# Attention block in two layers on 8 cores: two steps of scores and heads issued together, full-array work behind them

## The edit

Two steps make a block of TensorE work: scores of s and s+1, heads of s-3 and s-2, then turn of s-1, projections, values of s-1, output chunks of s, projections, turn of s ahead of the last of them, values of s, output chunks of s+1. Scores and heads of the two steps share a bank pair (the two halves of each), so the readers of a pair wait until both steps are written; the turned probabilities have two SBUF buffers. The projections, output chunks, sums and norms get new places, and ScalarE and VectorE follow the same blocks. The tail after the steps is ordered anew.

```diff
@@ -71,27 +71,36 @@
         all_units = [(kind, 1, c, None) for kind in "kq" for c in range(HCH)]
         return [all_units[0:2], all_units[2:5], all_units[5:8]][s - 5]
     half = s // 4 + 1
+    G = s // GSTEPS + 1
+    first = 4 * (half % 2) + 2 * (s % 2)
+    if 2 <= G <= LAST and s % GSTEPS == 6:
+        return [("k", G, HCH + c, None) for c in (0, 1)] if G < LAST else duo_units("k", G, 1, 0)
+    if 2 <= G <= LAST and s % GSTEPS == 7:
+        return [("q", G, c, None) for c in range(HCH)]
+    if G == 3 and s % GSTEPS < 2:
+        return [("k", 2, HCH + 2 + s % 2, None)]
     if half < HALVES - 1:
-        first = 4 * (half % 2) + 2 * (s % 2)
         return [("k" if s % 4 < 2 else "q", half // 2, c, None) for c in (first, first + 1)]
     if s in (LAST_STEP, LAST_STEP + 1):
-        return duo_units("kq"[s - LAST_STEP], LAST, 1, 0)
+        return duo_units("q", LAST, 1, 0)[s - LAST_STEP:][:1]
     if s < LAST_STEP + 6:
         n = s - LAST_STEP - 2
         return [("kq"[n // 2], LAST, HCH + 2 * (n % 2), 1)]
     return []
 
 
-def next_values(s):
-
-    return [[], [0, 1]][s] if s < 2 else [s]
+def block_values(s):
+
+    return [s] if s == 0 else [s - 1, s]
 
 
 
 FIRST_UNITS = duo_units("k", 0, 0, 0) + duo_units("q", 0, 0, 0)
 PROJ = list(FIRST_UNITS)
-for _s in range(STEPS):
-    PROJ += next_units(_s) + [("v", _v, 0, None) for _v in next_values(_s)]
+for _s in range(0, STEPS, 2):
+    PROJ += next_units(_s) + [("v", _v, 0, None) for _v in block_values(_s)[:-1]]
+    PROJ += next_units(_s + 1) + [("v", _s, 0, None)]
+PROJ.append(("v", STEPS - 1, 0, None))
 NTH = {unit: n for n, unit in enumerate(PROJ)}
...
-        _step = 2 + _c // 2 if _h == 0 else _c if _h % 2 == 0 else _c // 2 if _h < HALVES - 3 else 0
-        OUT_AT.setdefault(4 * _h + 5 + _step, []).append((_h, _c, None))
-for _s, _h, _d in ((LAST_STEP + 4, HALVES - 2, 0), (LAST_STEP + 6, HALVES - 1, 0), (LAST_STEP + 7, HALVES - 2, 1),
-                   (STEPS, HALVES - 1, 1)):
+        _step = 9 if _h == 0 else 4 * _h + 7 + (min(_c, 2) if _h % 2 == 0 else 0)
+        OUT_AT.setdefault(_step, []).append((_h, _c, None))
+for _s, _h, _d in ((LAST_STEP + 5, HALVES - 2, 0), (LAST_STEP + 7, HALVES - 1, 0), (STEPS, HALVES - 2, 1),
+                   (STEPS + 1, HALVES - 1, 1)):
...
-SUM_TURN_AT = {11: 0, 19: 1, 26: 2}
-LN_TURN_AT = {4: 2, 13: 3, 21: 4, 28: 5}
+SUM_TURN_AT = {12: 0, 20: 1, 28: 2}
+LN_TURN_AT = {4: 2, 14: 3, 22: 4, 30: 5}
...
+def heads_up_to(s):
+
+    return s + 2 if s % 2 == 1 and s < STEPS - 1 else s + 1
...
-        probsT = sb("probsT", [P, 4, P])
+        probsT = sb("probsT", [P, 2, 4, P])
...
+        def half_cols(s):
+
+            return slice(s % 2 * 4 * SEQ, (s % 2 + 1) * 4 * SEQ)
...
             def probsT_copy(s):
                 act.wait_ge(turn_full, s + 1)
-                wait(act, heads_full, s)
-                act.activation(probsT[:, :, :], turn_ps[:, :, :], ACT.Copy).then_inc(probsT_done, 1)
+                wait(act, heads_full, s - 1)
+                act.activation(probsT[:, s % 2, :, :], turn_ps[:, :, :], ACT.Copy).then_inc(probsT_done, 1)
...
             def heads_high(s):
                 half, i = half_of(s), step_of(s)[2]
-                act.wait_ge(heads_full, s + 1)
+                act.wait_ge(heads_full, heads_up_to(s))
...
             split_high("wq", HCOL, INNER, w_rest_loaded["wq"])
-            for s in range(STEPS):
+            for s in range(0, STEPS, 2):
+                first, second = next_units(s), next_units(s + 1)
+                if s >= 4:
+                    heads_high(s - 3)
+                if s in LN_TURN_AT:
+                    h_raw_out(LN_TURN_AT[s])
+                    h_high(LN_TURN_AT[s])
+                exp(s)
+                for unit in first[:1]:
+                    proj_copy(unit)
                 if s >= 2:
                     heads_high(s - 2)
-                if s in LN_TURN_AT:
-                    h_raw_out(LN_TURN_AT[s])
-                units = next_units(s)
-                for unit in units[:len(units) // 2]:
+                for unit in first[1:]:
                     proj_copy(unit)
-                exp(s)
-                if s in LN_TURN_AT:
-                    h_high(LN_TURN_AT[s])
-                for unit in units[len(units) // 2:]:
-                    proj_copy(unit)
+                exp(s + 1)
                 if s == 0:
                     split_high("wv", 0, INNER, w_loaded["wv", 0])
-                if s >= 1:
+                else:
+                    proj_copy(("v", s - 1, 0, None))
                     probsT_copy(s - 1)
-                for v in next_values(s):
-                    proj_copy(("v", v, 0, None))
-                if s + 1 in SUM_TURN_AT:
-                    sum_copy(SUM_TURN_AT[s + 1])
-                if s == STEPS - 2:
-                    sum_copy(LAST)
-
+                for unit in second:
+                    proj_copy(unit)
+                probsT_copy(s)
+                proj_copy(("v", s, 0, None))
+                if s + 2 in SUM_TURN_AT:
+                    sum_copy(SUM_TURN_AT[s + 2])
+
+            proj_copy(("v", STEPS - 1, 0, None))
+            sum_copy(LAST)
             act.activation(table_out[:, :], minus_half[:, 0:1], ACT.Gelu)
+            heads_high(STEPS - 3)
             heads_high(STEPS - 2)
             probsT_copy(STEPS - 1)
+            gelu(0, 0)
...
             def less_max(s):
-                sc = scores_ps[:, :, 0:4 * SEQ].rearrange("p r (g k) -> p r g k", k=SEQ)
+                sc = scores_ps[:, :, half_cols(s)].rearrange("p r (g k) -> p r g k", k=SEQ)
                 e = probs[:, s % 2, :, :].rearrange("p (r j) (b k) -> p r (j b) k", r=2, k=SEQ)
                 top = row_max[:, s % 2, :].rearrange("p (r g) -> p r g", r=2)
-                dve.wait_ge(scores_full, s + 1)
+                dve.wait_ge(scores_full, s // 2 * 2 + 2)
...
             def heads_low(s):
                 half, i = half_of(s), step_of(s)[2]
-                dve.wait_ge(heads_hi_done, s + 1)
+                dve.wait_ge(heads_hi_done, heads_up_to(s))
...
             split_low("wk", HCOL, INNER)
-            for s in range(STEPS):
+            for s in range(0, STEPS, 2):
                 less_max(s)
+                less_max(s + 1)
                 if s == 0:
                     h_low_part(1)
                     split_low("wq", HCOL, INNER)
                 if s in SUM_TURN_AT:
                     add_residual(SUM_TURN_AT[s])
+                    ln_stats(SUM_TURN_AT[s] + BEHIND_SUM)
+                normalise(s)
+                if s >= 4:
+                    heads_low(s - 3)
                 if s >= 2:
                     heads_low(s - 2)
-                if s in SUM_TURN_AT:
-                    ln_stats(SUM_TURN_AT[s] + BEHIND_SUM)
-                normalise(s)
-                if s == 1:
+                normalise(s + 1)
+                if s == 0:
                     ln_stats(2)
 
+            heads_low(STEPS - 3)
+            heads_low(STEPS - 2)
+            dve.wait_ge(small_loaded, 32)
             add_residual(LAST)
-            heads_low(STEPS - 2)
             ln_stats(6)
...
-                wait(pe, sub_done, s)
+                wait(pe, sub_done, s // 2 * 2)
...
-                wait(pe, heads_lo_done, s)
+                wait(pe, heads_lo_done, s if s % 2 == 1 else s - 1)
...
             for unit in FIRST_UNITS:
                 proj(unit)
-            for s in range(STEPS):
+            for s in range(0, STEPS, 2):
                 if s == 0:
                     ln_turn(1)
                 scores(s)
+                scores(s + 1)
+                if s >= 4:
+                    heads(s - 3)
                 if s >= 2:
                     heads(s - 2)
-                if s in SUM_TURN_AT:
-                    sum_turn(SUM_TURN_AT[s])
-                if s in LN_TURN_AT:
+                if s == STEPS - 2:
                     ln_turn(LN_TURN_AT[s])
-                for unit in next_units(s):
-                    proj(unit)
-                if s >= 1:
+                    proj(("v", s - 1, 0, None))
                     turn(s - 1)
-                for v in next_values(s):
-                    proj(("v", v, 0, None))
+                else:
+                    if s >= 2:
+                        turn(s - 1)
+                    if s in SUM_TURN_AT:
+                        sum_turn(SUM_TURN_AT[s])
+                    if s in LN_TURN_AT:
+                        ln_turn(LN_TURN_AT[s])
+                    for unit in next_units(s):
+                        proj(unit)
+                    if s >= 2:
+                        proj(("v", s - 1, 0, None))
                 for chunk in OUT_AT.get(s, ()):
                     output(*chunk)
-
-            sum_turn(LAST)
+                units = next_units(s + 1)
+                for unit in units[:-1]:
+                    proj(unit)
+                turn(s)
+                for unit in units[-1:]:
+                    proj(unit)
```

(92 more changed lines are left out.)

## The computation

```python
h = _ln(x, g1, be1)
x = _attn(h, h, Wq1, Wk1, Wv1, Wo1, bo1) + x
h = _ln(x, g2, be2)
x = _attn(h, context, Wq2, Wk2, Wv2, Wo2, bo2) + x
h = _ln(x, g3, be3)
y = h @ Wp + bp
a, gate = (y[..., :FF_HID], y[..., FF_HID:])
x = a * jax.nn.gelu(gate, approximate=False) @ W2 + b2 + x
...
q = (x @ Wq).reshape(b, n, HEADS, DHEAD)
k = (ctx @ Wk).reshape(b, m, HEADS, DHEAD)
v = (ctx @ Wv).reshape(b, m, HEADS, DHEAD)
sim = jnp.einsum('bihd,bjhd->bhij', q, k) * scale
attn = jax.nn.softmax(sim, axis=-1)
out = jnp.einsum('bhij,bjhd->bihd', attn, v).reshape(b, n, INNER)
return out @ Wo + bo
```

## Baseline

| | |
|---|---|
| median of 3 runs | 194.57 us (192.33 to 194.69) |
| profiled execution, its own time | 194.12 us |
| its span on the slowest core | 192.3 us (cores 186.9 to 192.3) |
| TensorE busy | 180.3 us, 94% |
| VectorE busy | 137.0 us, 71% |
| ScalarE busy | 127.2 us, 66% |
| GpSimd busy | 69.8 us, 36% |

### Profiler output for the unedited kernel

One profiled execution on the slowest core, in us unless ns is written; L12 is line 12 of the kernel. 1 busy time (PEld: TensorE's weight loads), 2 busy tenths in 40 slices (PEclk: granted clock), 3 DMA queues, 4 the chain that ended last, 5 costly groups with the idle time before them and its releaser, 6 DMA issues.

```text
span 192.3 us, 6819 instructions; the slowest of 8 cores (186.9 to 192.3 us)
## 1 busy us (share of the span) xinstructions
PE 180.3 (94%) x2884; PEld 151.9 (79%) x2884; DVE 137.0 (71%) x280; ACT 127.2 (66%) x238; POOL 69.8 (36%) x117
## 2 busy tenths in 40 slices
PE   6659999989999999999999999999998899999995
PEld 6558889867777787778777787778886789799994
DVE  0350988779747669977776798887749989764752
ACT  3066888978855577877775679777744966866350
POOL 1170169684444404475440063840005360054100
PEclk9956999999999999999999999999999999999999
DMA  5892335040000000000000000000000000000101
GB/s 104 223 301 82 109 57 209 5 114 2 3 3 0 3 3 0 3 0 3 5 3 0 3 2 3 3 3 0 3 0 3 5 3 0 3 3 0 40 20 55
DMA packets 4110, 6.67 MB, mean 35 GB/s; under 512 B 976, under 2 KB 2384, under 8 KB 4080
## 3 DMA queue, kind: packets, MB, share of 16 engines
q1 hardware_dynamic: 3648, 5.97, 11.1%
q10 hardware_dynamic: 432, 0.27, 0.6%
HBM read 5.71 MB, written 0.52 MB: 32 GB/s over the span
## 4 chain that ended last, share of the span: by engine, by line
PE 63%; DVE 11%; POOL 9%; issue 8%; DMA 4%; ACT 3%; ACTq 0%; POOLq 0%
PE proj_ps L662 12%; PE proj_ps L663 9%; PE proj_ps L664 9%; PE scores_ps L728 7%; PE turn_ps L742 4%; PE heads_ps L755 4%; DMA be_col<-in_ln_b 4%; PE heads_ps L812 4%; PE sum_ps L662 4%; PE sum_ps L664 3%; PE sum_ps L663 3%; POOL z L318 3%; POOL h_lo L325 3%; DVE row_max L562 3%; DVE probs L565 2%
## 5 line engine op out<-in xcount | busy, mean ns | idle before, releaser
L562 DVE TENSOR_REDUCE row_max<-scores_ps 128x8 f32<-128x512 f32 x32 | 22.0, 687 | 19.8 <-PE scores_ps L728 19.8
L447 ACT ACTIVATE heads_hi<-heads_ps 128x512 fp32r<-128x512 f32 x32 | 19.2, 600 | 24.4 <-PE heads_ps L755 24.3
L571 DVE TENSOR_REDUCE row_sum<-probs 128x8 f32<-128x512 f32 x32 | 21.9, 683 | 11.6 <-ACT probs L441 10.9
L728 PEld LDWEIGHTS scores_ps<-keys,queries 64*64 64x64 f32 x1024 | 17.9, 134 | 11.7 <-issue 7.1
L575 DVE TENSOR_TENSOR probs<-probs,row_inv 128x512 f32<-128x512 f32 x32 | 23.3, 728 | 1.1
L582 DVE TENSOR_TENSOR heads_lo<-heads_ps,heads_hi 128x512 fp32r<-128x512 f32 x32 | 21.8, 682 | 2.3 <-ACT heads_hi L447 2.3
L307 POOL TENSOR_TENSOR var_eps<-mean_var,eps_sb 128x2 f32<-128x2 f32 (+1 forms) x8 | 1.6, 200 | 60.1 <-DVE mean_var L540 60.1
L441 ACT ACTIVATE probs<-probs 128x512 f32<-128x512 f32 x32 | 20.1, 627 | 5.0 <-DVE probs L565 5.0
L565 DVE TENSOR_TENSOR probs<-scores_ps,row_max 128x512 f32<-128x512 f32 x32 | 22.1, 692 | 1.1
L728 PE MATMUL scores_ps<-keys,queries 64*64 64x64 f32 x1024 | 22.2, 224 | 0.6 <-ACT queries L431 0.6
L431 ACT ACTIVATE queries<-proj_ps 128x512 f32<-128x512 f32 x32 | 19.0, 594 | 5.6 <-PE proj_ps L664 5.5
(11 more groups left out here) (118 smaller groups left out, 418.1 us busy)
## 6 DMA issues: line engine op xcount, KB each, us to landing
wo_raw<-in_wo SPq DMA_DIRECT2D x2, 512.0 KB, 6.4
wq_raw<-in_wq SPq DMA_DIRECT2D x2, 256.0 KB, 7.3
wv_raw<-in_wv SPq DMA_DIRECT2D x1, 512.0 KB, 8.7
wq_raw<-in_wq SPq DMA_DIRECT2D x1, 512.0 KB, 3.9
wp_raw<-in_wp SPq DMA_DIRECT2D x1, 512.0 KB, 6.5
out_y<-xs SPq DMA_DIRECT2D x8, 64.0 KB, 1.5
c_raw<-in_ctxT SPq DMA_DIRECT2D x1, 384.0 KB, 8.6
wk_raw<-in_wk SPq DMA_DIRECT2D x1, 384.0 KB, 3.9
```

Of the source, the lines that this page charges most:

```text
L562: dve.tensor_reduce(top, sc, AX_X, ALU.max).then_inc(max_done, 1)
L571: dve.tensor_reduce(row_sum[:, s % 2, :], e, AX_X, ALU.add).then_inc(norm_sum_done, 1)
L728: mm = pe.matmul(scores_ps[c * SEQ:(c + 1) * SEQ, r, (2 * j + b) * SEQ:(2 * j + b + 1) * SEQ], queries[rows, chunk, cols], keys[rows, chun ...
```

## On the chip

Run time went up by 13.7%.

The changed kernel takes 220.59 us (219.1 to 221.45), the kernel before on the same chip 193.87 us: a ratio of 1.137, 95% interval 1.125 to 1.149. It is 26.7 us slower; 199.5 us was forecast, with 206 as the upper end.

A forecast was written before the change was run, and what follows sets the result against it. TensorE, 94% busy, was taken to bound the kernel's middle. Eleven full blocks +7 us, two with a norm perhaps 0.5 us more each, last blocks -1 to -2, summed as about +5 on 194.6: 199.5 us, range 191.5 to 206.

The forecast's parts named there:

- The saved switches: Each block: one entry to and one exit from 64x64 products saved, 0.3 us, 4 to 5 us over 16 blocks.
- The wait in the middle blocks: Steps 2 to 23: TensorE idles about 1 us at the turn, net +0.6 us per full block, +7 us.
- The reason given for it: Mid-block, the turn of s waits for ScalarE's copy of s-1's turn, its eighth activation, ending at 6.3 to 6.6 us.
- The late stage: Last blocks: few projections, latency-bound before; pairs gain or lose little, -1 to -2 us with the saved switches.
- The sum itself: Whole kernel: the terms were added to about +5 us on 194.6, giving 199.5 us.
- The strongest way to the other side: ScalarE's chain is shorter, the turn's wait vanishes, saved switches remain: 189.5 us; faster by over 2% got 0.13.

The follow-up runs named there:

- three reorderings: Changed kernel with output chunks ahead of the second turn, turned-probabilities copy early, or residual and statistics behind the division: 210.94, 221.45, 220.49 us; all together 217.26 us.

## Looking back

### Why the prediction was wrong

**The main cause.** The change issues the steps in pairs (a block is two steps, s and s+1). That starts two softmaxes at once and puts the transpose of the first step's probabilities ("the turn of s") in the middle of the block, behind a chain of maximum, subtraction, exp, sum and division on VectorE and ScalarE and behind the copy of the previous transpose. TensorE has too little independent work ahead of that transpose, because most output chunks stand behind it. The changed kernel waits at the transposes 15.4 us (7.9 for ScalarE's copy, 7.5 for VectorE's division), the kernel before 0.4 us; all listed waits of TensorE sum to 30.4 us, before to 9.5, and 4.8 us of the new ones are projections that wait for ScalarE to empty their bank. With the output chunks put ahead of the second transpose, and the parts of the heads that they need made earlier, the waits at the transposes fell to 4.2 us, those of the chunks rose from 1.8 to 5.7, and the time came to 210.9 us, from a ratio of 1.137 to 1.096. That shows about 8 of the 26.7 us as order alone; the rest of this attribution rests on the waits in the trace, and up to 6.8 us are clock, as below.

**The saved switches: right.** The prediction took 0.3 us a block for one entry to and one exit from the 64x64 products less. Scores and heads of two steps take 2.03 us instead of twice 1.10, and one entry (0.09 us above the pitch, the distance from one full-array product to the next) and most of one slow first product fall away with it: 0.3 us. The page "TensorEngine Tiling (Array Packing)" of the Trainium skill, section Key Properties, states that a change of tiling mode drains TensorE. The trace agrees as far as a start-to-start distance about 0.1 us longer at each change goes.

**The wait in the middle blocks: right in kind, low in size.** Forecast was about 1 us at the turn, net +0.6 us a block and about +8 us with the norms for steps 2 to 23. In an ordinary block (steps 10 and 11) ScalarE's copy ends 6.49 us into the block, where 6.3 to 6.6 was forecast, and TensorE stands 0.78 us at the turn (72.75 to 73.53 us). But it arrives there at 5.86 us and not at 5.4: two breaks of 0.16 and 0.18 us at projections whose bank isn't copied yet, and a product 0.1 us slower behind each, had been left out. Two steps of the kernel before with the same work would take 10.4 us (an estimate: twice 4.53 and two more output chunks of 0.70), the block takes 11.39, so it loses 1.0 us and not 0.6. Steps 2 to 23 took 117.0 us instead of 103.6, +13.5 us or 1.2 us a block. About 3.4 us of that are the blocks of steps 20 and 22, whose mean granted clock was 0.84 and 0.87 (0.16 of 10.93 us and 0.13 of 12.99 us).

**The reason given for it: too narrow.** The prediction made ScalarE's copy of the previous transpose, eighth in its queue, the thing waited for. With that copy moved to the front the kernel took 221.5 us, no less than the 220.6 us with it in place: the turn waited 11.2 us for VectorE's division instead, and projections waited longer for their banks (7.5 us for 4.8). In the ordinary block above the division ends at 72.41 and the copy at 73.38 us, a microsecond apart; in the block of steps 28 and 29, where the residual and the statistics stand ahead of the division, the copy ends at 171.39 and the division at 172.30 us. Shortening one shows the other. Of the orders tried, only the one with other work in front of the turn won time.

**The late stage: the step that failed.** The prediction held the last blocks to be bound by latency before and after and booked -1 to -2 us. They and the tail cost +12.4 us: 74.3 us after the scores of step 24 instead of 61.9, of which an estimated 1.2 us is work that the change moved there. A kernel with blocks from step 24 on only took 206.3 us, 13.8 us above the kernel before on its chip. Step by step, a latency was covered by the other steps' work: the listed waits of TensorE there were 0.44, 0.85, 0.17 and 0.45 us, together 1.9. Two of them, timeline of the kernel before:

```profile
147.64 0.66 PE L742 MATMUL turn_ps<-ident,probs 128*128 128x128 f32 x4 [0.44 <-DVE probs L575]
...
150.61 0.69 PE L755 MATMUL heads_ps<-probsT,vals 64*64 64x64 f32 x32 [0.85 <-ACT probsT L436]
```

In pairs the waits are 1.37, 2.05, 2.87 and 2.68 us at the turn, 0.26 at another turn and 1.82 at the first late output chunk, together 11.1 us. That is 9.1 us more. The rest is mostly clock: 0.14 of the 12.39 us of steps 28 and 29, and 0.04 of the 41.5 us behind step 30, 3.4 us in all. Little projection work does not make pairing harmless; it removes what could have stood in front of the wait.

**What the sum had no term for.** Two things. In steps 0 and 1 a block takes 10.5 us for 8.8; a start 1.1 us earlier hides part of it, and that is luck, with a granted clock of 0.90 instead of 0.81 up to there. The other is the clock later on. On the slowest core four stretches of 3 to 4 us ran at 1.2 instead of 2.4 GHz, after waits of 0.97, 1.12, 2.87 and 1.82 us; by the windows they cost up to 6.8 us. The cores of the changed kernel with the highest mean clock, 0.984, still need 214.1 and 214.2 us, where those of before at 1.000 need 187; 0.016 of 214 us is 3.4 us, so some 24 us are schedule and the clock comes on top. "TensorE: Matmul & The Clock Gate" of the Trainium skill, Part 1, says that the array is held at 1.2 GHz unless its activity releases 2.4; the trace agrees as far as that the low stretches begin at the end of a wait or, once, about 1.2 us behind it, though waits of 1.37, 2.05 and 2.68 us had none behind them.

**The sum itself** has a slip: its terms, +7 us, about 0.5 us each for two norms and -1 to -2 us, make +6 to +7 us and not the +5 that was added, so about 201 us. That is small beside a miss of 21 us.

**The strongest way to the other side** was a vanishing wait and 189.5 us. In the run with output chunks ahead of the turn the wait nearly vanished in ordinary blocks, 10.60 us for 11.39, and the kernel was still 18 us slower than before. Its listed waits still sum to 22.0 us, 6.4 of them behind the scores of step 24.

**How the loss divides** is settled between stages: with blocks in steps 0 to 23 alone 16.3 us, from step 24 on alone 13.8 us. They sum to 30.1 and not 26.7 us; with the late blocks alone the mean clock behind step 24 was 0.91, in the changed kernel 0.95, about 3 us, and nothing further tests it. Nor was it tested how the kernel would do with another split of banks. Readers of scores and heads must wait for both steps of a pair, since the pair shares its banks; "PSUM — Partial Sum Buffer" of the Trainium skill, section PSUM bank collisions raise a hardware error, says that two engines can't access one bank within the same partition at the same time. No run here tries it, and what that wait alone costs stays open.

### What to carry to other kernels

Grouping small products to save mode switches is worth what the switches cost, here 0.3 us a block of about 9 us; against it stands every latency that the old interleaving had covered. Before pairing steps, list for the transpose in the middle all chains that must have ended (both engines' and the bank's) and the work that may be issued ahead of it; work behind it in the queue doesn't fill the wait. Do this for the stage with the least independent work first: there the loss was the largest for its share of the span (for like work about 11.2 on 61.9 us, against 14.7 on 103.6), and waits that outlast the available work can take the clock along.

### What the runs showed that was not expected

Waits as short as 0.97 and 1.12 us stood ahead of stretches at 1.2 GHz of some 3.5 us, each costing up to 1.7 us, while waits of 1.37, 2.05 and 2.68 us in the same trace (they end at 150.7, 160.2 and 184.3 us) had none behind them: the length of one wait doesn't tell. Moving one copy of 0.6 us to the front of ScalarE's queue removed 7.9 us of waits on it and left the time as it was, with the mean clocks of the cores at 0.930 to 0.968 instead of 0.961 to 0.984. And three reorderings that took 210.9, 221.5 and 220.5 us alone took 217.3 us together.
